# An attention layer on eight cores: maxima of the cross-attention shared by VectorE and ScalarE, feed-forward weights in quarters, new orders

## The chip, the cores and the metric

One Trainium2 chip, all eight of its NeuronCores, each on its own two of the sixteen batch rows; nothing is exchanged between cores. The time is device microseconds of the slowest core for one launch. Cores 0 to 3 lie on one die, 4 to 7 on the other.

## What is computed

One decoder layer in fp32 for x of 16 x 112 x 256 and a context of 16 x 375 x 256, with 16 heads of 16 channels:

```python
x = layernorm(tgt, ln1); q, k, v = split(x @ sa_wqkv)
wei = softmax(masked(q k^T / 16)); result = tgt + (wei v) @ sa_wproj + sa_bproj
xq = layernorm(result, ln2); xs = layernorm(src, ln2)
k2, v2 = split(xs @ ed_wkv); q2 = xq @ ed_wq
wei2 = softmax(q2 k2^T / 16); result = result + (wei2 v2) @ ed_wproj + ed_bproj
h = relu(layernorm(tgt, ln3) @ ff_w1 + ff_b1)
result = result + h @ ff_w2 + ff_b2
```

The softmax subtracts the maximum of each row of scores ahead of the exponential, so each head's scores are made twice: once with the queries on the partitions, to find the maxima, and once transposed, with the negated maxima added by a matmul, for the exponential and the product with the values.

## The kernel before

Each engine runs a list of named steps that is written out by hand in program_steps (line 35). A step stands in the lists of all engines that have a part in it, and each engine goes through its list strictly in order; semaphores hold a step until what it reads is there and what it overwrites has been read. Batch rows are b = 0, 1. In steps of attention u = 0, 1 is the self-attention of b = u, and u = 2, 3 the cross-attention of b = u - 2.

PSUM has eight banks: three "misc" banks, which all projections and transposes use in turn (a step waits until the reader of the step three before it in the list is done); a quad of four banks, xb, for the attention scores; and one, pvb, for the products with the values. The quad is what the change is about. Every step max1, sc1, max2 and sc2 fills all four banks, one for each 32-row group of the array, and the next such step may write banks 0 and 1 (pair 0) and banks 2 and 3 (pair 1) only when the reader of the step before has read that pair (pair_free, line 296).

The steps are:
- mT, keep, xTa, xTv: the mask transposed; matmuls of a constant that keep the array busy; x normalised and turned (xTa is read by ScalarE, xTv by DVE).
- q1, k1, v1: projections of the self-attention (line 584 is the helper that issues these, and also ff1, ff2, k2, v2 and q2). max1(b): scores for the maxima, the mask being put into the quad by ScalarE first (pre); DVE reduces them (line 521).
- nm(u, m): DVE splits the negated maxima into two bf16 parts, TensorE turns them, ScalarE copies them out. sc1(b), sc2(b, q): transposed scores, with the maxima from nm; ScalarE takes the exponential, pair by pair (line 427). pv(u, q, jp): product with the values (line 741). att(u): DVE turns and divides. o3(u): output projection.
- stats1, norm1, stats_s, norm_s, stats2, norm2: layer norms on DVE, with the power of -0.5 on POOL. sT(b, k): context turned; k2(b, m), v2(b, c): its projections. xq, q2: queries of the cross-attention.
- max2(b, m, par): the scores of four heads, 112 x 375 each, one head to a bank (line 696); DVE reduces pair 0, then pair 1, each 112 x 750 elements to 112 x 2 (line 528). There are eight such steps.
- ff1(m), ff2(b, part): feed-forward, in eight and four pieces; DVE adds up the four parts. fin(b): POOL adds them to the result. The store ends it.

```python
for jp in range(2):
    i = V.tensor_reduce(negm[:, BG + b, m * PR + par, 2 * jp:2 * jp + 2], xb[0:T, 2 * jp:2 * jp + 2, 0:S],
                        axis=AX_X, op=ALU.max, negate=True)
    dve.held(i, s_xf, upto(s_xf, (s, jp))).then_inc(s_mx, 1)
```

SP issues all loads on one queue, in the order of its list: x in two halves, vectors, the weights, the context (two transfers for each b), the row biases. The feed-forward weights wf1 and wf2 are one transfer of 1 MB each, and each step of ff1 or ff2 waits for the whole.

## Time and profile before

| | us |
|---|---|
| runs timed, median of 2 | 92.28 (91.78 to 92.77) |
| the profiled execution | 91.4 |
| its span on the slowest core (core 1), first to last instruction | 89.9 |
| spans of cores 0 to 3 | 89.5 to 89.9 |
| spans of cores 4 to 7 | 79.5 to 82.0 |
| TensorE busy on core 1 | 83.3 |
| DVE, ScalarE, POOL busy on core 1 | 50.6, 36.6, 10.2 |

The span counts from the first to the last instruction of one core; the execution's own time has about 1.5 us around it. PE is TensorE's matmuls, PEld its weight loads, DVE VectorE, ACT ScalarE, POOL GpSimd, SP the engine that issues the transfers. An fp32 matmul shows as two records. Matmuls overlap in the array, so in a timeline a line of them can begin ahead of the end of the line before it; the chain of waits counts each stretch once. The granted clock is TensorE's, as a share of 2.4 GHz.

### The profile page before, as it was taken

How to read it: one execution, taken by the hardware profiler on the slowest of the kernel's cores; microseconds unless marked ns; L12 is line 12 of the kernel's file. 1: busy time of each engine (PE TensorE's matmuls, PEld its weight loads, DVE VectorE, ACT ScalarE, POOL GpSimd, SP SyncE). 2: the span in 40 equal slices, each digit the busy share in tenths (PEclk: the TensorE clock that was granted, in tenths of full speed). 3: DMA queues.
4: the chain of work that ended last, by engine and by line, in shares of the span. 5: the costliest groups of instructions: out<-in, count | busy, mean ns of one | idle time of the engine just before them, and what ended most of it. 6: DMA issues, size and time to landing. Idle time of an engine off the chain costs nothing.

```text
span 89.9 us, 1909 instructions; the slowest of 8 cores (79.5 to 89.9 us)
## 1 busy us (share of the span) xinstructions
PE 83.3 (93%) x767; PEld 55.8 (62%) x767; DVE 50.6 (56%) x126; ACT 36.6 (41%) x61; POOL 10.2 (11%) x22
## 2 busy tenths in 40 slices
PE   1998976999999999999999999999999999999960
PEld 0327956889767656846643864466646668769730
DVE  3476759969638157659778831776329012700750
ACT  1405721958799252203052236302371546736000
POOL 5730030900300020000200000000000000030030
PEclk9999998888888888888888888888888888888887
DMA  0879999998000000000000000000000000000003
GB/s 8 109 228 285 308 266 287 270 362 326 31 0 0 7 4 0 0 0 0 7 0 0 0 0 0 0 0 7 0 0 0 0 0 7 0 0 7 0 10 92
DMA packets 2540, 5.89 MB, mean 66 GB/s; under 512 B 442, under 2 KB 890, under 8 KB 2276
## 3 DMA queue, kind: packets, MB, share of 16 engines
q1 hardware_dynamic: 2532, 5.78, 22.5%
q8 instruction: 6, 0.10, 0.5%
q14 instruction: 2, 0.02, 0.1%
HBM read 5.55 MB, written 0.23 MB: 64 GB/s over the span
## 4 chain that ended last, share of the span: by engine, by line
PE 80%; DMA 10%; SPq 4%; DVE 1%; POOLq 1%; issue 1%; DVEq 0%
PE misc L584 40%; DMA wf_sb<-wf 10%; PE xb L696 10%; PE pvb L741 9%; PE xb L716 6%; PE misc L762 4%; SPq L323 3%; PE xb L686 2%; PE misc L630 2%; PE xb L709 2%; PE misc L754 1%; PE xb L676 1%; PE xb L711 1%; PE misc L644 1%; POOLq L149 1%; PE xb L665 1%
## 5 line engine op out<-in xcount | busy, mean ns | idle before, releaser
L528 DVE TENSOR_REDUCE negm<-xb 112x2 f32<-112x750 f32 x16 | 14.3, 934 | 8.1 <-PE xb L696 8.1
L427 ACT ACTIVATE prob<-xb 125x896 f32<-125x896 f32 (+1 forms) x16 | 13.8, 914 | 10.0 <-PE xb L716 7.5
L584 PE MATMUL misc<-wf_sb,hT 128*112 128x256 f32 x32 | 10.3, 454 | 0.0
L696 PE MATMUL xb<-k2t,q2z 32*112 32x375 f32 x64 | 9.7, 603 | 0.0
L584 PE MATMUL misc<-xT,wf_sb 128*128 128x224 f32 x32 | 8.4, 413 | 0.7 <-DMA wf_sb<-wf 0.7
L741 PE MATMUL pvb<-prob,v 125*17 125x112 f32 (+1 forms) x256 | 8.7, 289 | 0.0
L741 PEld LDWEIGHTS pvb<-prob,v 125*17 125x17 f32 (+1 forms) x256 | 6.7, 106 | 2.7 <-issue 2.3
L584 PEld LDWEIGHTS misc<-xT,wf_sb 128*128 128x128 f32 x32 | 6.8, 221 | 2.5 <-issue 2.2
L584 PEld LDWEIGHTS misc<-wf_sb,hT 128*112 128x112 f32 x32 | 5.9, 204 | 3.4 <-issue 2.4
L584 PE MATMUL misc<-wv_sb,xsT 128*125 128x256 f32 x24 | 7.6, 449 | 0.0
L543 DVE STREAM_TRANSPOSE ot<-pvb 128x512 f32<-128x512 f32 x4 | 2.9, 717 | 8.4 <-PE pvb L741 8.4
L584 PE MATMUL misc<-xsT,wk_sb 128*128 128x375 f32 x16 | 7.2, 579 | 0.0
L350 POOL TENSOR_TENSOR rstd<-veps,mhalf 125x3 f32<-125x3 f32 (+2 forms) x5 | 3.5, 708 | 31.4 <-DVE veps L446 31.4
L405 ACT ACTIVATE hT<-misc,vecs 128x224 f32<-128x224 f32 x8 | 3.3, 444 | 8.7 <-PE misc L584 8.7
L590 PE MATMUL xb<-warm 128*128 128x512 bf16 x11 | 4.8, 627 | 1.9 <-DVE warm L457 1.9
L716 PE MATMUL xb<-q2z,k2t 32*125 32x224 f32 x96 | 6.6, 398 | 0.0
L362 POOL TENSOR_TENSOR tb<-tb,fa 112x256 f32<-112x256 f32 x2 | 1.4, 722 | 42.5 <-DVE fa L565 42.5
L565 DVE TENSOR_TENSOR fa<-misc,fa 112x256 f32<-112x256 f32 x6 | 2.5, 423 | 6.1 <-PE misc L584 6.0
L584 PEld LDWEIGHTS misc<-wv_sb,xsT 128*125 128x125 f32 x24 | 5.0, 219 | 1.5 <-issue 0.9
L696 PEld LDWEIGHTS xb<-k2t,q2z 32*112 32x112 f32 x64 | 3.3, 194 | 4.0 <-DVE negm L528 2.2
L716 PEld LDWEIGHTS xb<-q2z,k2t 32*125 32x125 f32 x96 | 5.4, 215 | 0.1
L412 ACT ACTIVATE v<-misc 125x256 f32<-125x256 f32 x6 | 2.3, 384 | 7.2 <-PE misc L584 7.2
(90 smaller groups left out, 109.6 us busy)
## 6 DMA issues: line engine op xcount, KB each, us to landing
...
wk_sb<-wk SPq DMA_DIRECT2D x2, 256.0 KB, 9.3
wq_sb<-wq SPq DMA_DIRECT2D x2, 256.0 KB, 5.2
wv_sb<-wv SPq DMA_DIRECT2D x2, 256.0 KB, 10.7
rowb<-row_bias SPq DMA_DIRECT2D x1, 336.0 KB, 10.2
wpe_sb<-wpe SPq DMA_DIRECT2D x1, 256.0 KB, 14.5
wps_sb<-wps SPq DMA_DIRECT2D x1, 256.0 KB, 14.6
```

What stands on the lines that cost most here:

```text
L323: nc.sync.dma_start(dst, source).then_inc(s_load[s[1]], 16)
L350: i = G.tensor_tensor(rstd[0:rows, w, b, 0:n], veps[0:rows, w, b, 0:n], mhalf[0:rows, 0:n], ALU.pow)
L405: act.held(A(hT[:, m, :], bank[:, 0:NT], ACT.Relu, bias=fbias[m]), *full).then_inc(s_read["act"], 1)
L427: i = A(prob[0:n, slot_of(s, jp), :, :], xb[0:n, 2 * jp:2 * jp + 2, 0:MP * T], ACT.Exp, scale=SCALE)
L528: i = V.tensor_reduce(negm[:, BG + b, m * PR + par, 2 * jp:2 * jp + 2], xb[0:T, 2 * jp:2 * jp + 2, 0:S], axis=AX_X, op=ALU.max, negate=True)
L543: dve.held(V.transpose(ot[:, :, :].rearrange("p x i -> p (x i)"), pvb[:, :]), s_pv, upto(s_pv, pe_od.last("pv", u))).then_inc(s_ot, 1)
L584: i = M(dst, lhs(k), rhs(k), start=(k == 0), stop=(k == n - 1))
L590: i = M(xb[:, n % JJ, :], warm[:, 0:P], warm[:, :], start=True, stop=True)
L696: i = M(xb[0:T, j, 0:S], q2z[b][rows, m, par, :], k2t[b][rows, m, :], start=True, stop=True)
L716: i = M(xb[0:SC, j, r * PR * T:(r + 1) * PR * T], k2t[b][rows, m, c * SC:(c + 1) * SC], q2z[b][rows, m, :, :].rearrange("p r t -> p (r t)" ...
L741: mm = M(pvb[32 * g:32 * g + VW, col:col + T], vals, prob[0:n, slot, jo, at:at + T], start=opens, stop=closes, skip_group_check=True)
L762: i = M(bank[0:T, 0:C], aT[:, k, 0:T], w[:, k, :], start=(k == 0), stop=(k == KT - 1))
```

## The change

The second bank pair of each max2 step is no longer reduced from PSUM by DVE. A new step mc on ScalarE copies it to a new SBUF tile, pairs, and a new step mr on DVE, which may stand later in DVE's list, takes the maxima from there. The next quad step waits for mc, in place of DVE, ahead of its pair 1, and nm of the cross-attention waits for mr too. wf1 and wf2 come in four transfers each, and each ff1 or ff2 step waits for its own quarter alone. x comes in one transfer; its statistics and normalisation are split by b, b = 1 first, with the mask's making put behind them. All five lists are in new orders; mT is behind k1(0) on TensorE, all k2 and two v2 steps are ahead of the first max2, and all sc2 steps behind the last one. The old lists and the tiles' and semaphores' declarations are left out here.

```diff
 def program_steps():
     pe = [
+        ('keep', 0, 14), ('xTa',), ('xTv',), ('k1', 0), ('mT',), ('k1', 1), ('q1', 0), ('q1', 1), ('v1', 1), ('max1', 0), ('sT', 0, 0), ('sT', 0, 1),
+        ('ff1', 3), ('v1', 0), ('v2', 0, 2), ('max1', 1), ('nm', 0, 0), ('ff1', 2), ('k2', 0, 0), ('ff1', 6), ('sc1', 0), ('nm', 1, 0), ('sT', 1, 1),
+        ('v2', 0, 1), ('pv', 0, 0, 0), ('pv', 0, 0, 1), ('k2', 0, 1), ('sc1', 1), ('o3', 0), ('sT', 1, 0), ('pv', 1, 0, 0), ('pv', 1, 0, 1),
+        ('ff1', 4), ('ff2', 1, 1), ('k2', 1, 0), ('xq', 0), ('o3', 1), ('q2', 0), ('k2', 1, 1), ('max2', 0, 0, 1), ('xq', 1), ('ff1', 7),
+        ('max2', 0, 0, 0), ('q2', 1), ('max2', 0, 1, 0), ('v2', 0, 0), ('max2', 0, 1, 1), ('ff1', 1), ('ff1', 0), ('max2', 1, 0, 0), ('v2', 1, 0),
+        ('max2', 1, 0, 1), ('v2', 1, 1), ('max2', 1, 1, 0), ('nm', 2, 1), ('ff2', 1, 3), ('max2', 1, 1, 1), ('nm', 2, 0), ('ff2', 0, 1),
+        ('sc2', 0, 2), ('ff1', 5), ('ff2', 1, 0), ('sc2', 0, 0), ('pv', 2, 2, 1), ('nm', 3, 0), ('v2', 1, 2), ('sc2', 0, 1), ('pv', 2, 2, 0),
+        ('pv', 2, 0, 0), ('pv', 2, 0, 1), ('nm', 3, 1), ('sc2', 1, 0), ('ff2', 0, 2), ('ff2', 0, 3), ('sc2', 1, 1), ('pv', 2, 1, 0), ('pv', 2, 1, 1),
+        ('ff2', 0, 0), ('sc2', 1, 2), ('pv', 3, 0, 1), ('pv', 3, 0, 0), ('pv', 3, 1, 1), ('pv', 3, 1, 0), ('pv', 3, 2, 0), ('pv', 3, 2, 1), ('o3', 2),
+        ('ff2', 1, 2), ('o3', 3),
     ]
     act = [
+        ('xTa',), ('k1', 0), ('mT',), ('pre', 'max1', 0, 0), ('k1', 1), ('pre', 'max1', 0, 1), ('v1', 1), ('sT', 0, 0), ('sT', 0, 1),
+        ('pre', 'max1', 1, 0), ('pre', 'max1', 1, 1), ('ff1', 3), ('v1', 0), ('v2', 0, 2), ('nm', 0, 0), ('pre', 'sc1', 0, 0), ('pre', 'sc1', 0, 1),
+        ('ff1', 2), ('k2', 0, 0), ('ff1', 6), ('sc1', 0), ('nm', 1, 0), ('pre', 'sc1', 1, 0), ('pre', 'sc1', 1, 1), ('sT', 1, 1), ('v2', 0, 1),
+        ('k2', 0, 1), ('sc1', 1), ('sT', 1, 0), ('ff1', 4), ('k2', 1, 0), ('k2', 1, 1), ('mc', 0, 0, 1), ('ff1', 7), ('mc', 0, 0, 0), ('mc', 0, 1, 0),
+        ('v2', 0, 0), ('mc', 0, 1, 1), ('ff1', 1), ('ff1', 0), ('mc', 1, 0, 0), ('mc', 1, 0, 1), ('v2', 1, 0), ('v2', 1, 1), ('mc', 1, 1, 0),
+        ('nm', 2, 1), ('mc', 1, 1, 1), ('nm', 2, 0), ('sc2', 0, 2), ('ff1', 5), ('sc2', 0, 0), ('nm', 3, 0), ('v2', 1, 2), ('sc2', 0, 1),
+        ('nm', 3, 1), ('sc2', 1, 0), ('sc2', 1, 1), ('sc2', 1, 2),
     ]
     dve = [
+        ('stats1', 1), ('stats1', 0), ('norm1', 1), ('norm1', 0), ('mask',), ('xTv',), ('stats_s', 0), ('q1', 0), ('q1', 1), ('norm_s', 0),
+        ('max1', 0), ('nm', 0, 0), ('stats_s', 1), ('max1', 1), ('nm', 1, 0), ('norm_s', 1), ('att', 0), ('o3', 0), ('stats2', 0), ('att', 1),
+        ('norm2', 0), ('ff2', 1, 1), ('xq', 0), ('o3', 1), ('stats2', 1), ('q2', 0), ('norm2', 1), ('max2', 0, 0, 1), ('xq', 1), ('max2', 0, 0, 0),
+        ('mr', 0, 0, 0), ('max2', 0, 1, 0), ('q2', 1), ('mr', 0, 1, 0), ('max2', 0, 1, 1), ('mr', 0, 0, 1), ('max2', 1, 0, 0), ('mr', 0, 1, 1),
+        ('max2', 1, 0, 1), ('nm', 2, 1), ('nm', 2, 0), ('max2', 1, 1, 0), ('mr', 1, 0, 0), ('max2', 1, 1, 1), ('ff2', 1, 3), ('mr', 1, 1, 1),
+        ('ff2', 0, 1), ('mr', 1, 0, 1), ('nm', 3, 0), ('mr', 1, 1, 0), ('ff2', 1, 0), ('nm', 3, 1), ('ff2', 0, 2), ('att', 2), ('ff2', 0, 3),
+        ('ff2', 0, 0), ('att', 3), ('ff2', 1, 2), ('o3', 2), ('o3', 3),
     ]
     pool = [
+        ('stats1', 1), ('stats1', 0), ('stats_s', 0), ('stats_s', 1), ('resid',), ('stats2', 0), ('stats2', 1), ('fin', 0), ('fin', 1),
     ]
     sp = [
+        ('load', 'x'), ('load', 'vecs'), ('load', 'wk1'), ('load', 'src0'), ('load', 'wq1'), ('load', 'wv1'), ('load', 'src1'), ('load', 'wf1_1'),
+        ('load', 'wf2_2'), ('load', 'wv2'), ('load', 'wf1_3'), ('o3', 0), ('load', 'wk2'), ('o3', 1), ('load', 'rowb'), ('load', 'wps'),
+        ('load', 'wq2'), ('load', 'wf1_0'), ('load', 'wpe'), ('load', 'wf2_3'), ('load', 'wf2_0'), ('load', 'wf1_2'), ('load', 'wf2_1'), ('o3', 2),
+        ('o3', 3),
     ]
...
-    NORMS = {"stats1": (0, BG, T), "norm1": (0, BG, T), "stats_s": (1, 3, SC), "norm_s": (1, 3, SC),
+    NORMS = {"stats1": (0, 1, T), "norm1": (0, 1, T), "stats_s": (1, 3, SC), "norm_s": (1, 3, SC),
...
+        pairs = sb("pairs", [T, 2 * MP, 2, S])
...
-        signalled(s_mx, [(t, jp) for t in maxes for jp in range(2)])
+        signalled(s_mx, [(t, jp) for t in maxes for jp in range(1 if t[0] == "max2" else 2)])
+        signalled(s_mc, [("max2",) + t[1:] for t in act_od.of("mc")])
+        signalled(s_mr, dve_od.of("mr"))
...
         def pair_free(engine, i, s, jp):
 
             prev = before_in(quads, s, 1)
-            if prev:
+            if prev and prev[0] == "max2" and jp == 1:
+                engine.held(i, s_mc, upto(s_mc, prev))
+            elif prev:
                 done = s_mx if prev[0] in ("max1", "max2") else s_ex
                 engine.held(i, done, upto(done, (prev, jp)))
...
+            for n in range(FF_PARTS):
+                f = slice(n * FT // FF_PARTS, (n + 1) * FT // FF_PARTS)
+                c = slice(f.start * P, f.stop * P)
+                loads[f"wf1_{n}"] = (wf1_sb[:, :, c], wf1[:, :, c])
+                loads[f"wf2_{n}"] = (wf2_sb[:, f, :], wf2[:, f, :])
...
+                elif kind == "mc":
+                    b, m, par = s[1:]
+                    i = A(pairs[:, MP * b + PR * m + par, :, :], xb[0:T, 2:4, 0:S], ACT.Copy)
+                    act.held(i, s_xf, upto(s_xf, (("max2",) + s[1:], 1))).then_inc(s_mc, 1)
...
                 elif kind == "stats1":
-                    row_stats(s, lambda j: tb[:, j, :], lambda j: (s_load[f"x{j}"], 16))
+                    row_stats(s, lambda j: tb[:, s[1], :], lambda j: (s_load["x"], 16))
                 elif kind == "norm1":
-                    normalise(s, ("stats1",), lambda j: tb[:, j, :], lambda j: xn[:, j, :])
+                    normalise(s, ("stats1", s[1]), lambda j: tb[:, s[1], :], lambda j: xn[:, s[1], :])
...
                 elif kind == "max2":
                     b, m, par = s[1:]
-                    for jp in range(2):
-                        i = V.tensor_reduce(negm[:, BG + b, m * PR + par, 2 * jp:2 * jp + 2], xb[0:T, 2 * jp:2 * jp + 2, 0:S],
-                                            axis=AX_X, op=ALU.max, negate=True)
-                        dve.held(i, s_xf, upto(s_xf, (s, jp))).then_inc(s_mx, 1)
+                    i = V.tensor_reduce(negm[:, BG + b, m * PR + par, 0:2], xb[0:T, 0:2, 0:S], axis=AX_X, op=ALU.max, negate=True)
+                    dve.held(i, s_xf, upto(s_xf, (s, 0))).then_inc(s_mx, 1)
+                elif kind == "mr":
+                    b, m, par = s[1:]
+                    i = V.tensor_reduce(negm[:, BG + b, m * PR + par, 2:4], pairs[:, MP * b + PR * m + par, :, :], axis=AX_X, op=ALU.max, negate=True)
+                    dve.held(i, s_mc, upto(s_mc, ("max2",) + s[1:])).then_inc(s_mr, 1)
...
-                    last = (("max1", u) if u < BG else dve_od.last("max2", u - BG, m), 1)
+                    last = (("max1", u), 1) if u < BG else (dve_od.last("max2", u - BG, m), 0)
                     dve.wait_ge(s_zero, 1)
+                    if u >= BG:
+                        dve.wait_ge(s_mr, upto(s_mr, dve_od.last("mr", u - BG, m)))
                     dve.held(V.tensor_copy(heads[:, :, :, 0], negm[:, u, mps, :]), s_mx, upto(s_mx, last)).then_inc(s_hi, 1)
...
-                        pe.held(i, s_norm, upto(s_norm, ("norm1",)))
+                        pe.held(i, s_norm, upto(s_norm, ("norm1", b)))
...
-                    pe.wait_ge(s_load["wf1"], 16)
+                    pe.wait_ge(s_load[f"wf1_{s[1] * FF_PARTS // FT}"], 16)
...
-                    pe.wait_ge(s_load["wf2"], 16)
+                    pe.wait_ge(s_load[f"wf2_{part}"], 16)
```

## Rows read from the trace of the kernel before

**Rows 1.** The page of the slowest core: span, busy time, busy tenths, DMA rate, chain by line
```profile
span 89.9 us, 1909 instructions; the slowest of 8 cores (79.5 to 89.9 us)
...
PE 83.3 (93%) x767; PEld 55.8 (62%) x767; DVE 50.6 (56%) x126; ACT 36.6 (41%) x61; POOL 10.2 (11%) x22
...
PE   1998976999999999999999999999999999999960
...
GB/s 8 109 228 285 308 266 287 270 362 326 31 0 0 7 4 0 0 0 0 7 0 0 0 0 0 0 0 7 0 0 0 0 0 7 0 0 7 0 10 92
...
PE misc L584 40%; DMA wf_sb<-wf 10%; PE xb L696 10%; PE pvb L741 9%; PE xb L716 6%; PE misc L762 4%; SPq L323 3%; PE xb L686 2%; PE misc L630 2%; PE xb L709 2%; PE misc L754 1%; PE xb L676 1%; PE xb L711 1%; PE misc L644 1%; POOLq L149 1%; PE xb L665 1%
```

**Rows 2.** The view of the cores: span and mean granted clock
```profile
core 5: 82.0 us, clock 0.973
...
die 0 (median of its cores): 89.7 us, clock 0.839
die 1 (median of its cores): 80.2 us, clock 1.000
```

**Rows 3.** Timeline of TensorE, core 1: start us, length us, tile, records, [idle before, releaser]
```profile
8.61 1.78 PE L584 MATMUL misc<-xT,wq_sb 128*128 128x224 f32 x8 [0.44 <-ACT xT L377]
...
12.44 1.11 PE L676 MATMUL xb<-k1t,q1z 32*112 32x112 f32 x32 [0.54 <-ACT k1t L399]
14.26 3.94 PE L584 MATMUL misc<-xT,wf_sb 128*128 128x224 f32 x16 [0.70 <-DMA wf_sb<-wf]
```

**Rows 4.** Chain of waits in order of time, core 1: start us, length us, what
```profile
4.86 9.26 DMA wf_sb<-wf
...
39.06 0.99 PE xb L696 x8
...
54.74 1.11 PE xb L696 x8
...
57.19 1.45 PE xb L696 x6
...
59.23 1.26 PE misc L584 x4
...
66.23 1.61 PE xb L696 x8
...
83.50 1.25 PE misc L762 x4
```

**Rows 5.** Groups of instructions by line and shape: busy us, mean ns | idle before
```profile
L528 DVE TENSOR_REDUCE negm<-xb 112x2 f32<-112x750 f32 x16 | 14.3, 934 | 8.1 <-PE xb L696 8.1
L427 ACT ACTIVATE prob<-xb 125x896 f32<-125x896 f32 x12 | 10.4, 914 | 7.5 <-PE xb L716 7.5
```

**Rows 6.** DMA issues near 2.4 us: KB each, us from issue to landing
```profile
wk_sb<-wk SPq DMA_DIRECT2D x1, 256.0 KB, 4.1
```

**Rows 7.** Timeline of the start, core 1, SP and DVE
```profile
2.44 0.43 SPq L323 DMA_DIRECT2D wk_sb<-wk  x1
...
3.14 0.43 DVE L439 BATCH_NORM_STATS2 stats<-tb 112x6 f32<-112x256 f32 x1 [0.31 <-DMA tb<-x]
...
4.92 0.43 DVE L439 BATCH_NORM_STATS2 stats<-tb 112x6 f32<-112x256 f32 x1 [1.35 <-DMA tb<-x]
...
5.74 0.21 DVE L473 CAST identb<-ident 112x112 bf16<-112x112 f32 x1
...
6.13 0.47 DVE L478 TENSOR_SCALAR maskt<-causal,pad 112x112 bf16<-112x112 f32 x2
...
6.67 0.73 DVE L453 TENSOR_SCALAR xn<-tb,mv,rstd 112x256 f32<-112x256 f32 x2
...
8.21 0.51 DVE L498 TENSOR_SCALAR xT<-misc,vecs 128x224 f32<-128x224 f32 x1 [0.81 <-PE misc L611]
```

**Rows 8.** Timeline of TensorE on core 5
```profile
9.40 3.32 PE L584 MATMUL misc<-xT,wq_sb 128*128 128x224 f32 x8 [1.21 <-DMA wq_sb<-wq]
```

**Rows 9.** Busy time by stretch on core 5: clock, DMA share and GB/s end the row
```profile
10.00:12.00 2.00, 2.00 (x7) 1.82 (x6) 0.62 (x1) 0.65 (x1) 0.00 (x0) 0.50 0.99 303
```

More of the change, by code:

```diff
@@ L597, in _ @@
                     ahead = sum(pe_od.at[t] < pe_od.at[s] for t in miscs)
-                    assert ahead < MISC_BANKS
                     for _ in range(s[2]):
-                        M(misc[ahead][:, 0:KEEP_COLUMNS], warm[:, 0:P], warm[:, 0:KEEP_COLUMNS], start=True, stop=True)
+                        M(misc[ahead % MISC_BANKS][:, 0:KEEP_COLUMNS], warm[:, 0:P], warm[:, 0:KEEP_COLUMNS], start=True, stop=True)
                 if kind in MISC_READER:
```

13 lines of the change are left out of this document (5 added, 8 removed), and 22 rows, old and new, of tables (act, dve, pe).

## The prediction

> **What bounds the kernel now.** I read the page first: TensorE is busy for 83.3 of 89.9 us, and in the busy tenths it stands at 9 from the eighth slice to the last but two, so the end is set by TensorE's own order of work; the chain of waits agrees, with one piece that is not TensorE's, 10% for the feed-forward weight's transfer [rows 1]. The view of the cores comes second: die 0 runs at a granted clock of 0.84 of full speed on average and ends at 89.7 us, die 1 at 1.0 and 80.2 [rows 2]. The time is die 0's, so lengths below are core 1's. Third come the places in which TensorE does not work though work exists; only these can be won, because the change leaves every matmul as it is.
>
> At the start, TensorE's timeline shows two: 0.54 us before the first self-attention maxima (ScalarE has to read k1) and 0.70 us before the first ff1 step, whose releaser is the transfer of the weight wf1 [rows 3]. Together 1.24 us. In the cross-attention, the chain of waits gives a max2 step (four matmuls, eight records) 0.99 us when its banks are free; three of the eight steps take longer, 1.11, 1.45 and 1.61 us [rows 4], an excess of 0.12 + 0.46 + 0.62 = 1.20 us. All that can be removed ahead of the last value product is thus 1.24 + 1.20 = 2.44 us. Behind that product, which ends at 83.5 where the chain goes on with o3 [rows 4], both kernels have the same tail (o3, last ff2, o3, fin, store), which costs the same.
>
> **The change part by part.**
>
> *Start, x in one transfer, statistics in two halves, mask behind them.* The second half of x reached DVE at 4.92 on core 1, the two normalisations ran from 6.67 to 7.40 [rows 7]. The single transfer can land at the first half's time at best (3.14) and at the second's at worst [rows 7]; I take the worst, since its last packets stand where x1's stood. Statistics of half 1, then of half 0 (each 0.43, plus about 0.35 for the two small steps), rstd on POOL, two normalisations of 0.37: the last is ready near 7.6, 0.2 later than now. The mask step now follows: its conversions and additions took from 5.74 to 6.60, 0.86 us, so DVE gets to xTv at 8.45 and has its first output at 8.45 + 0.51 = 8.96 [rows 7]. That looks 0.3 late, but only the second matmul half of k1 needs it; the first half needs ScalarE's output, as q1 does now at 8.61 [rows 3], and covers 0.4 us. So k1 starts near 8.55 and does not stall: 0, with bounds of -0.4 (x early) and +0.35 (cover gone).
>
> *Start, order.* mT is behind k1 and v1(1) stands between q1 and max1. A v1 step is nearly 1 us, more than the 0.54 that max1 waits, and ScalarE's two mask copies are issued between its k1 reads as now: the 0.54 goes. After max1 come sT(0), which needs norm_s(0) on DVE. DVE has that behind two q1 reads; I get 13.8 against TensorE at 14.1. That is what is late next, by nothing or by little.
>
> *Transfers.* wk1 was issued at 2.44 [rows 7] and landed 4.1 later [rows 6], at 6.54, and wf1 at 4.86 + 9.26 = 14.12 [rows 4]; between them wq1, wq2, src0 and wf1 arrive, 256 + 256 + 375 + 1024 = 1911 KB in 7.6 us, 251 KB/us. At this rate the new queue lands src0 at 8.0, wq1 9.1, wv1 10.1, src1 11.6, wf1_1 12.6, wf2_2 13.6, wv2 14.6, wf1_3 15.7, wk2 16.7, wps 19.0, wf1_2 25.2 and wf2_1, the last, at 26.2. TensorE's order needs wq1 at 10.4, wv1 at 12.0, wf1_1 near 15.0, wv2 17.2, wk2 20.8, wf1_3 22.5, wf1_2 33.4, wf2_1 34.4. Every one is in time by 1.3 us or more, so the 0.70 goes too. SP issues 23 transfers in place of 18, at 0.43 us each [rows 7] with little between, so the last is issued near 12, long ahead of its turn, and the output's two come long after. Resid on POOL gets rowb at 18.0 in place of 15.5; its reader is o3(0) near 31.
>
> *Maxima by two engines.* Removed: eight DVE reductions of 112x750 from PSUM at 0.934 us [rows 5]. Added: eight reductions of the same 750 elements from SBUF on DVE (mr) and eight copies of 750 elements on ScalarE (mc). No row shows either. A copy is bounded by the exponential of 896 elements, 0.914 us, and by that in proportion, 0.77 [rows 5]; I take 0.79. For mr the nearest row is the same reduction from PSUM; I take 0.9, with 0.77 (the elements alone) and 1.8 (twice it) as bounds. The Trainium skill, in "VectorE: DVE Perf Modes", section on the TRN2 errata, tabulates a PSUM source at 120 + N cycles and an SBUF source at 58 + N, which would make mr an estimated 0.84 us; by it the sum below stays what it is.
>
> What the split buys is when the banks come free. Today the second pair is free two reductions after the quad is written, 1.78 us (where that is too long, the chain has its longer pieces [rows 4]); afterwards pair 0 is free after one reduction and pair 1 after one copy, both within 0.95 us. Between two max2 steps the new order puts at least one step of ff1 (0.985, a quarter of four steps' 3.94 [rows 3]), q2, v2 or ff2 (1.26 [rows 4]). So each quad finds its banks free, provided DVE does not put a mr ahead of the reduction that frees pair 0. It does so four times; the closest is max2(0,1,1), where I get DVE done at 47.8 and TensorE there at 48.0. With ScalarE the closest is sc2(0,1): banks free at 66.4, TensorE there at 66.5.
>
> DVE's load: from the first max2 to the last nm of batch 1 I have 22.9 us, with 16 reductions (14.7), xq, q2, four nm and three ff2 reads (together 4.2), 18.9 us. Its slack is 4.0 us, or 0.5 per mr. DVE alone is the fuller engine there; ScalarE, which gets the copies on top, has eight of them (6.3 us) among reads of 0.35 to 0.45.
>
> *Scores late.* All six sc2 now follow the last max2. ScalarE needs 2 x 0.914 = 1.83 us per sc2 [rows 5]; between them TensorE has 2.2, 1.8, 1.7, 2.3 and 2.3 us of other steps (ff1, ff2, v2, and pv at about 0.5, 9% of 89.9 us over 16 steps [rows 1]). Two gaps are short by 0.05 to 0.13, and the second bank pair is needed later than the first. I charge 0.15 us for all such close meetings.
>
> **Sum.** 1.24 + 1.20 - 0.15 = 2.3 us. The last value product ends at 81.2 in place of 83.5, the span goes from 89.9 to 87.6, and the profiled execution from 91.4 to 89.1. The runs shown have a median of 92.28, 0.9 above the profiled one; with the same difference the new time is 90.0 us, 2.5% less. About 2% is what a measurement of this kernel can tell from no change, so this is just beyond it.
>
> **The rivals.**
>
> *Only part of it is won.* DVE and ScalarE meet TensorE within 0.1 to 0.3 us at half a dozen places; were each of six to cost 0.2 us, 1.2 of the 2.3 is lost: 91.2 us. For it: the small margins above. Against it: each miss gives later engines room to catch up.
>
> *The clock falls at the start.* On core 5 TensorE waited 1.21 us for wq1 and then took 3.32 us for the two q1 steps that take 1.78 on core 1 [rows 3, 8]; this stretch ran at a granted clock of 0.50 [rows 9], the lower of the two levels, 1.2 GHz, and the core ended at 82.0 against 80.2 for its die [rows 2]. The new order has mT no longer ahead of k1 and TensorE idle before the transposes and after them, some 0.3 and 0.35 us; if one core of die 0 falls the same way, 1.8 us come back: 90.0 + 1.8 = 91.8. Against it: wk1 stands third in the queue, and the 14 keep-warm matmuls stay.
>
> *The quarter transfers are slow; this one ends slower than before.* The feed-forward weights come as eight pieces of 256 KB, half of them in rows of 1 KB per partition. In the second slice, with x and vecs in small rows, 109 GB/s moved, where later slices have 228 to 362 [rows 1]. At 109 GB/s a piece takes 2.4 us instead of 1.0; eight such put wf2_1 at 26.2 + 11.2 = 37.4, 3.0 us behind ff2(1,1), where TensorE, in its fixed order, stands still: 90.0 + 3.0 = 93.0. It decides from about 2.0 us a piece, where the 8.2 us of lead are used up. Against it: wk1, wq1 and wq2 of 256 KB come in the slices of 228 to 308 [rows 1]. The Trainium skill, in "DMA: Bandwidth & Descriptors", section Bandwidth, advises batches of 1 MiB or more for 75% of the peak, which is this rival's rule and speaks against the quarters; the slices named show no such loss at 256 KB.
>
> *DVE becomes the bound.* If mr costs more than 0.9 + 0.5 = 1.4 us, the nm steps, and sc2 behind them, wait. At 1.8 us each it is 8 x 0.4 = 3.2 us: 93.2, also slower than before. For it there is only that no row shows a reduction from SBUF of this size.
>
> **How the numbers follow.** The forecast, 90.0, has 0.60; part of it, 91.2, 0.20; the clock, 91.8, 0.10; the transfers, 93.0, 0.05; DVE, 93.2 and up, 0.05. Faster by over 2% is below 90.4: the forecast and little else, 0.60. Slower by over 2% is above 94.1 and needs one of the last two at a price beyond the one given, or with the clock: 0.07. The rest, 0.33, is within 2%. The range: everything won, x early too (2.44 + 0.4), and a run 0.5 below the median (the runs shown spread by that much) give 88.9, rounded to 88.8; upward it takes in the clock's case with the same spread, 92.3.
>
> **What would show it.** Right: the first ff1 has no wait for a transfer; max1 has none for k1; all eight max2 pieces of the chain are 0.99 us; mc near 0.79, mr near 0.9; last pv ends near 81; granted clock of die 0 still 0.81. Wrong: a wait for wf or wq on TensorE, a stretch at 0.5 near 9 us on die 0, waits of sc2 for prob or nmT over 0.3 us in all, mr over 1.4 us, or k1 starting after 9.0.

## The result, and the profile after

The changed kernel takes 85.14 us (median of 12 executions, 79.87 to 89.21); the kernel before, timed beside it, 91.80 (10 executions, 91.42 to 93.64). The median of 85.14 is the time of no execution: six of the twelve took 79.87 to 81.80 us, with no core fallen to a clock of 0.81, and six took 88.47 to 89.21, with one pair of cores or more fallen; the median lies halfway between the two groups. The ratio given by the measurement is 0.874, with a 95% interval of 0.867 to 0.881 (the ratio of the medians is 0.927): it is taken over the executions near each kernel's fastest, which for the changed kernel are of the first group, while the kernel before, with no execution under 91.42, had none of that kind in this series. The forecast was 90.0 us, in a range of 88.8 to 92.3. What was forecast of the order of work came nearly as written; what was taken as given, the granted clock, did not stay.

The page of the slowest core after (core 4), from an execution of the first group; its last line is the chain of waits, by line of kernel.py:

```profile
span 78.4 us, 1936 instructions; the slowest of 8 cores (76.5 to 78.4 us)
...
PE 71.3 (91%) x767; PEld 47.9 (61%) x767; DVE 48.7 (62%) x127; ACT 42.2 (54%) x69; POOL 10.4 (13%) x23
...
PE   0997799999996699999999999999999999999950
...
PEclk9999999999999999999999999999999999999999
...
PE misc L606 40%; PE pvb L762 9%; PE xb L717 9%; PE xb L737 6%; DMA tb<-x 5%; PE xb L697 3%; PE misc L783 2%; PE xb L730 2%; PE xb L707 2%; PE misc L651 2%; PE misc L775 2%; PE xb L732 1%; DVE stats L457 1%; POOLq L152 1%; DVE ot L565 1%
```

Against [rows 1], the weight's transfer is gone from the chain, and TensorE, still the bound, is busy for 12 us less with the same 767 matmul records. A change that leaves every matmul as it is can't do that by order: the row PEclk stands at 9 to the end. The view of the cores says the same of all eight, where die 0 had 0.839 before [rows 2]:

```profile
core 3: 76.7 us, clock 1.000
core 4: 78.4 us, clock 0.998
...
die 0 (median of its cores): 76.9 us, clock 1.000
die 1 (median of its cores): 77.5 us, clock 1.000
```

So two things have to be told apart: what the order saves at one clock, and the clock. In every execution's list of cores the clock falls by pairs, cores 0 and 1, 2 and 3, 4 and 5, 6 and 7: both cores of a pair go to 0.81 or neither does. In the traces the fall comes 12 to 14 us after the start, but for one pair, cores 4 and 5 of e3 below, where it comes between 18.5 and 19; no traced core came back from it to 1.0. Three more pairs without a trace have mean clocks of 0.851 to 0.886, where an early fall gives about 0.84; a later fall would explain them. One of them is the changed kernel's. The table has the medians of core spans, at 1.0 over cores with a mean clock of at least 0.99, at 0.81 over those with about 0.84, and counts every execution whose cores are listed (for the changed kernel one more than the twelve timed):

| | clock 1.0 | clock 0.81 | pairs fallen | executions with no pair fallen |
|---|---|---|---|---|
| before, beside the first four experiments | 80.1 | 89.8 | 80 of 116 | 0 of 29 |
| changed kernel | 77.0 | 86.9 | 8 of 52 | 7 of 13 |

At one clock the change saves 3.1 us (at 1.0) and 2.9 us (at 0.81), where 2.3 was forecast. The rest, 8 to 10 us in the executions in which no pair falls (by the two groups of times, and by the spans), is the clock.

The two new operations and the reduction left on PSUM, from the groups of instructions after (busy us, mean ns, idle before):

```profile
L422 ACT ACTIVATE pairs<-xb 112x750 f32<-112x750 f32 x8 | 6.4, 796 | 5.5 <-PE xb L717 5.5
L545 DVE TENSOR_REDUCE negm<-xb 112x2 f32<-112x750 f32 x8 | 7.5, 938 | 2.4 <-PE xb L717 2.1
...
L549 DVE TENSOR_REDUCE negm<-pairs 112x2 f32<-112x750 f32 x8 | 7.4, 925 | 0.0
```

The copy was put at 0.79 and takes 0.796; the maxima from SBUF were put at 0.9 and take 0.925, nearly as long as the PSUM reduction's 0.938 (0.934 before, [rows 5]). The Trainium skill, in "VectorE: DVE Perf Modes", section on the TRN2 errata, would have made the SBUF reduction an estimated 0.84; the trace differs, and the measurement decides.

### The profile page after: what moved, and what is told of

Read it like the earlier page. It is cut to its first block, busy times and chain, and to the rows that moved or that the text cites. A ratio compares the mean times of both kernels' runs of the same rounds, so it can differ in the third digit from the quotient of the medians.

```text
span 78.4 us, 1936 instructions; the slowest of 8 cores (76.5 to 78.4 us)
## 1 busy us (share of the span) xinstructions
PE 71.3 (91%) x767; PEld 47.9 (61%) x767; DVE 48.7 (62%) x127; ACT 42.2 (54%) x69; POOL 10.4 (13%) x23
## 4 chain that ended last, share of the span: by engine, by line
PE 80%; DVE 6%; DMA 5%; issue 3%; POOLq 1%; POOL 1%; ACT 1%; DVEq 0%
PE misc L606 40%; PE pvb L762 9%; PE xb L717 9%; PE xb L737 6%; DMA tb<-x 5%; PE xb L697 3%; PE misc L783 2%; PE xb L730 2%; PE xb L707 2%; PE misc L651 2%; PE misc L775 2%; PE xb L732 1%; DVE stats L457 1%; POOLq L152 1%; DVE ot L565 1%
## 5 line engine op out<-in xcount | busy, mean ns | idle before, releaser
L422 ACT ACTIVATE pairs<-xb 112x750 f32<-112x750 f32 x8 | 6.4, 796 | 5.5 <-PE xb L717 5.5
L545 DVE TENSOR_REDUCE negm<-xb 112x2 f32<-112x750 f32 x8 | 7.5, 938 | 2.4 <-PE xb L717 2.1
L606 PE MATMUL misc<-wf_sb,hT 128*112 128x256 f32 x32 | 8.3, 388 | 0.0
L762 PEld LDWEIGHTS pvb<-prob,v 125*17 125x17 f32 (+1 forms) x256 | 5.6, 97 | 3.5 <-issue 3.2
L364 POOL TENSOR_TENSOR rstd<-veps,mhalf 112x1 f32<-112x1 f32 (+1 forms) x6 | 4.0, 674 | 27.6 <-DVE veps L464 27.6
L549 DVE TENSOR_REDUCE negm<-pairs 112x2 f32<-112x750 f32 x8 | 7.4, 925 | 0.0
L717 PE MATMUL xb<-k2t,q2z 32*112 32x375 f32 x64 | 7.2, 519 | 0.0
L606 PEld LDWEIGHTS misc<-xT,wf_sb 128*128 128x128 f32 x32 | 5.6, 190 | 1.3 <-issue 1.0
L606 PE MATMUL misc<-xsT,wk_sb 128*128 128x375 f32 x16 | 5.8, 486 | 0.0
L416 ACT ACTIVATE k2t<-misc 128x375 f32<-128x375 f32 x4 | 1.9, 480 | 5.3 <-PE misc L606 5.3
```

Source lines behind the costliest of these rows:

```text
L364: i = G.tensor_tensor(rstd[0:rows, w, b, 0:n], veps[0:rows, w, b, 0:n], mhalf[0:rows, 0:n], ALU.pow)
L422: i = A(pairs[:, MP * b + PR * m + par, :, :], xb[0:T, 2:4, 0:S], ACT.Copy)
L545: i = V.tensor_reduce(negm[:, BG + b, m * PR + par, 0:2], xb[0:T, 0:2, 0:S], axis=AX_X, op=ALU.max, negate=True)
L549: i = V.tensor_reduce(negm[:, BG + b, m * PR + par, 2:4], pairs[:, MP * b + PR * m + par, :, :], axis=AX_X, op=ALU.max, negate=True)
L606: i = M(dst, lhs(k), rhs(k), start=(k == 0), stop=(k == n - 1))
L717: i = M(xb[0:T, j, 0:S], q2z[b][rows, m, par, :], k2t[b][rows, m, :], start=True, stop=True)
```

## The experiments

What was run are variants of the kernel before (B) and of the changed kernel (A), each beside runs of B on the same chip. How often pairs fall differs from series to series, so the last column is B's count beside that variant; A itself was not run again beside them. Pairs in one execution are not independent draws; the executions without any fall are counted too. The diffs show the parts of the lists and of the code in which the change lies, not whole lines of them.

| kernel | us, median (range) | pairs fallen | executions with none | spans at 1.0 / 0.81 | B's pairs |
|---|---|---|---|---|---|
| e1, B, waits filled | 91.90 (91.61 to 92.80) | 33 of 48 | 0 of 12 | 80.1 / 89.9 | 80 of 116 |
| e2, B, quarters | 91.53 (91.22 to 92.43) | 33 of 52 | 0 of 13 | 80.4 / 89.5 | 80 of 116 |
| e3, B, copied pairs | 91.46 (91.02 to 92.78) | 42 of 52 | 0 of 13 | 79.5 / 89.2 | 80 of 116 |
| e4, A, no copies | 90.93 (82.57 to 91.47) | 5 of 32 | 3 of 8 | 80.0 / 89.4 | 80 of 116 |
| e5, B, dense filling | 92.18 (92.05 to 92.49) | 21 of 24 | 0 of 6 | 80.3 / 90.1 | 36 of 44 |
| e6, A, wait put back | 80.75 (79.98 to 90.28) | 1 of 24 | 5 of 6 | 78.1 / 88.6 | 36 of 44 |
| e7, A, old x | 88.95 (80.91 to 89.49) | 7 of 32 | 2 of 8 | 77.0 / 87.2 | 36 of 44 |
| e8, B, ff1 ahead of max1 | 99.39 (98.48 to 100.72) | 24 of 32 | 0 of 8 | none / 94.6 (one core) | 36 of 44 |
| e9, B, new start | 92.39 (83.94 to 93.56) | 9 of 28 | 1 of 7 | 80.9 / 90.5 | 39 of 44 |
| e10, B, new loads | 91.78 (84.98 to 92.21) | 4 of 24 | 2 of 6 | 80.7 / 90.2 | 39 of 44 |
| e11, B, both | 91.23 (82.10 to 91.64) | 5 of 24 | 2 of 6 | 80.5 / 89.3 | 39 of 44 |
| e12, A, old start | 83.75 (82.90 to 90.65) | 1 of 24 | 5 of 6 | 79.2 / 88.8 | 39 of 44 |
| e13, B, new start, no wait | 82.25 (82.15 to 91.25) | 1 of 24 | 5 of 6 | 80.2 / 89.6 | 15 of 44 |
| e14, B, k1 first | 84.18 (82.23 to 92.85) | 2 of 24 | 4 of 6 | 80.2 / 89.5 | 15 of 44 |
| e15, B, mT later | 82.21 (82.07 to 82.46) | 0 of 24 | 6 of 6 | 80.3 / none | 15 of 44 |
| e16, A, old start, no wait | 89.74 (81.48 to 90.18) | 14 of 32 | 1 of 8 | 77.7 / 87.9 | 15 of 44 |
| e17, A, mT first | 88.60 (79.89 to 88.85) | 10 of 24 | 1 of 6 | 77.0 / 87.0 | 28 of 44 |
| e18, B, mT later, again | 82.28 (82.11 to 83.92) | 0 of 32 | 8 of 8 | 80.2 / none | 28 of 44 |

### Parts of the change, one at a time

**e1, the two waits at the start filled with light matmuls.**

```diff
-        ('k1', 1), ('max1', 0), ('ff1', 4)
+        ('k1', 1), ('fill', 1, 12), ('max1', 0), ('fill', 2, 16), ('ff1', 4)
```

> The kernel before, with 12 and 16 keep-busy matmuls put into TensorE's two waits of the start (ahead of max1(0) and of the first ff1); nothing else moves. Theory 1 (the granted clock of 0.81 is set off by TensorE stopping and starting again within the first 14 us): with the waits filled, the granted clock stays at 1.0 on all cores in about half of the executions, as it does in the changed kernel, and those take about 82 us; the others stay near 91.5. Theory 2 (it is the large transfers): the clock falls in every execution as before and the time stays 91.5 within 0.5. Theory 3 (it is how much dense work TensorE has done by then): a little denser, so the clock falls in every execution.

The ratio is 0.999 (0.995 to 1.003), and pairs fall as often as in B. Waits of TensorE that are filled with light work are not what lets the clock fall.

**e2, the feed-forward weights in quarters, in their old place in the queue.**

```diff
-        ('load', 'wf1'),
+        ('load', 'wf1_2'), ('load', 'wf1_0'), ('load', 'wf1_3'),
...
-                    pe.wait_ge(s_load["wf1"], 16)
+                    pe.wait_ge(s_load[f"wf1_{s[1] * FF_PARTS // FT}"], 16)
```

> The kernel before, with wf1 and wf2 in four transfers each, in the place of the one, quarters in the order of their use; TensorE's order is kept. The first ff1 waits for 256 KB and not for 1 MB, so its wait of 0.70 us goes (the quarter lands about 3 us sooner): at equal granted clock 0.5 to 0.8 us less, 91.0 us at 0.81. Theory 2 (the large transfers set off the lower clock): clock 1.0 on all cores in half of the executions or more, 81 to 82 us. Theories 1 and 3: the clock falls in every execution, or nearly.

The ratio is 0.997 (0.992 to 1.002), the span at 0.81 is 0.3 us shorter, and pairs fall as often. The quarters by themselves bring less than the wait that they remove (0.46 to 0.70 us on the cores at 0.81 of the profile before), and nothing of the clock.

**e3, only the second pair's copy and its maxima in SBUF, in the old order.**

```diff
+                    i = A(pairs[:, MP * b + PR * m + par, :, :], xb[0:T, 2:4, 0:S], ACT.Copy)
...
+                    i = V.tensor_reduce(negm[:, BG + b, m * PR + par, 2:4], pairs[:, MP * b + PR * m + par, :, :], axis=AX_X, op=ALU.max, negate=True)
```

> The kernel before, with only the second bank pair's copy on ScalarE and its maxima from SBUF (each mr right behind its max2, each mc behind the ScalarE step that stood there); all else kept. My sum: the three long max2 pieces shrink where DVE ends them last, 0.5 to 0.9 us of the 1.20 (two are ended by the exponential, which stays): 90.7 to 91.2 us at a clock of 0.81. Rival, that the orders and not the split make the difference in the cross-attention: no change beyond 0.3 us. For the clock all theories expect nothing, as this lies behind the first 38 us: 0.81 in every execution.

The ratio is 0.996 (0.989 to 1.002), the spans are 0.6 us shorter at either clock, and the pairs fall no less often than before. Of the three long max2 pieces [rows 4] the split mends one: on core 6, at 0.81, the piece of 1.45 us is down to 0.99, and those of 1.11 and 1.62 stay. These two do not wait for DVE. Each follows a sc2 step, and its last matmuls begin only when ScalarE's exponentials of that step are done; on core 1 of the profile before, TensorE waits 0.7 us in all for them, in two places. The exponentials there (start us, length us):

```profile
53.03 1.73 ACT L427 ACTIVATE prob<-xb 125x896 f32<-125x896 f32 x2 [1.93 <-PE xb L716]
...
65.02 1.73 ACT L427 ACTIVATE prob<-xb 125x896 f32<-125x896 f32 x2 [0.93 <-PE xb L716]
```

Their excess, 0.12 + 0.62 = 0.74 us of the 1.20, could thus only go with the order, which puts all sc2 behind the last max2.

**e4, the changed kernel without the split: both pairs reduced from PSUM by DVE.**

```diff
-            if prev and prev[0] == "max2" and jp == 1:
-                engine.held(i, s_mc, upto(s_mc, prev))
-            elif prev:
+            if prev:
```

> The changed kernel with all its orders and transfers, but both bank pairs of max2 reduced by DVE from PSUM, without mc and mr. If the split is what lets the max2 steps follow each other this closely, TensorE waits at each of them: two reductions take 1.78 us and the steps between them give 1.0 to 1.3, so 0.5 to 0.8 us for each of seven steps, 3.5 to 5.5 us more than the changed kernel at equal clock. Rival (orders alone do it): less than 1 us more. The clock, if it is decided by what happens ahead of 14 us: 1.0 on all cores in about half of the executions, as in the changed kernel; if by the density of the cross-attention: in more of them, as TensorE has more gaps.

The spans grow by 3.0 us at 1.0 and by 2.5 at 0.81, less than expected. The chain of waits of core 1, at 0.81 here, shows the place (start us, length us, what):

```profile
40.05 0.99 PE xb L715 x8
...
42.36 1.59 PE xb L715 x8
...
45.22 1.04 PE xb L715 x8
...
47.53 1.60 PE xb L715 x8
```

Every second max2 step waits some 0.6 us for its banks, and the four later ones repeat that (0.99, 1.65, 0.99, 1.59): 2.5 us in all, the whole loss. So the new order, which puts the eight steps close together, would without the split give back nearly all that it wins (80.0 and 89.4 us against B's 80.1 and 89.8); it is the split that makes it pay. The clock's falls stay at the changed kernel's rate, 5 of 32 pairs, so they hang neither on the copies nor on the maxima.

**e5, the wait ahead of max1 filled with dense work (a k1 step's matmuls once more), and e6, the changed kernel with that wait put back.**

```diff
-        ('k1', 1), ('max1', 0), ('ff1', 4)
+        ('k1', 1), ('fill', 1), ('max1', 0), ('ff1', 4)
```

> The kernel before, with one k1 step made a second time into a spare bank, right ahead of max1(0): TensorE's wait of 0.54 us there is filled with the same dense fp32 work as around it (its product is not read). In the runs so far the clock falls by pairs of cores, 80 of 116 pairs with the kernel before and 8 of 52 with the changed kernel, and the traces put the fall inside max1(0). Theory 1b (the step from waiting to max1 on both cores of a pair sets it off, and light filler was not enough): few pairs fall, 10 to 30%, and the time is near 82 in some executions. Theory 4 (the start's x, statistics and mask), theory 5 (which projection comes first): 60 to 75% of the pairs, 91.5 to 92.5 us.

```diff
-        ('q1', 1), ('v1', 1), ('max1', 0), ('sT', 0, 0)
+        ('q1', 1), ('max1', 0), ('v1', 1), ('sT', 0, 0)
```

> The changed kernel, with v1(1) behind max1(0) and not ahead of it on TensorE, so that max1 waits for DVE's read of q1 (about 0.7 us), as in the kernel before. Theory 1b: 60 to 75% of the pairs fall to 0.81, and nearly every execution is near 88.5 us. Theories 4 and 5: 10 to 20% of the pairs, as in the changed kernel, 79.5 to 81 us where none falls. At equal clock: up to 0.3 us more, as v1 still fills the later wait.

Both speak against the wait ahead of max1: filled in B, 21 of 24 pairs fall; put back in A, 1 of 24. At 1.0, e6's span is 1.1 us longer than the changed kernel's, where 0.3 at most was expected.

**e7, the changed kernel with x in two loads, its statistics together and the mask's steps ahead of the normalisation.**

```diff
-        ('stats1', 1), ('stats1', 0), ('norm1', 1), ('norm1', 0), ('mask',), ('xTv',)
+        ('stats1',), ('mask',), ('norm1',), ('xTv',)
...
-        ('load', 'x'),
+        ('load', 'x0'), ('load', 'x1'),
```

> The changed kernel with x in two transfers, its statistics and normalisation in one step each and the mask made ahead of the normalisation, as in the kernel before; TensorE's order stays. Theory 4: 60 to 75% of the pairs fall. Theories 1b and 5: 10 to 20%, as in the changed kernel. At equal clock all expect no change beyond 0.4 us, as I worked this part out at 0 with bounds of -0.4 and +0.35.

The spans, 77.0 and 87.2, are those of the changed kernel within 0.3 us: the new handling of x costs and brings about nothing, as forecast. Of the clock it says little: 7 of 32 pairs fall, near the changed kernel's 8 of 52, but in 6 of 8 executions against its 6 of 13.

**e8, B with four ff1 steps ahead of max1(0).** It asks whether the first maxima, which TensorE takes at the moment of the fall, cause it.

```diff
-        ('k1', 1), ('max1', 0), ('ff1', 4), ('ff1', 0), ('ff1', 7), ('ff1', 2), ('max1', 1)
+        ('k1', 1), ('ff1', 4), ('ff1', 0), ('ff1', 7), ('ff1', 2), ('max1', 0), ('max1', 1)
```

> The kernel before, with the first four ff1 steps ahead of max1(0): TensorE now waits about 2.3 us for the weight wf1 after k1, then does 4 us of dense work, and max1(0) follows without a wait. Theory 1b in its wide form (any restart into dense work): pairs fall at the first ff1, near 14.3 us, in 60% or more. Theory 1b in its narrow form (only max1, whose four row groups run at once, after a wait): the first fall is at max1(0) near 18.3, and in few pairs, as no wait stands ahead of it. Time at 0.81: 92.5 to 94, as the wait is longer.

24 of 32 pairs fall, at the same moment, although TensorE has nothing to do there. The stretches of core 3 (the stretch, its length, then TensorE's busy us with its records; the clock is the third number from the end):

```profile
12.00:13.00 1.00, 0.00 (x0) 0.00 (x0) 0.34 (x4) 0.00 (x0) 0.55 (x1) 0.89 0.85 275
13.00:14.00 1.00, 0.00 (x0) 0.00 (x0) 0.00 (x0) 0.00 (x0) 0.31 (x1) 0.81 0.99 273
14.00:20.00 6.00, 5.47 (x24) 4.75 (x28) 0.00 (x0) 0.45 (x1) 1.95 (x2) 0.63 1.05 296
```

The clock falls between 12 and 13 us with TensorE idle. So the matmuls of that moment are not the cause; that it lies ahead of them is inferred, and the later runs tried it. The wait for the weight, over 2 us long, costs more than expected, since behind it the clock stands at the lower level, 0.5, for some time (0.63 is the mean of the last stretch); 99.4 us were the price.

### The start: order, loads, and waits that got in the way

**e9, the changed kernel's start in B; e10, its first loads in B; e11, both; e12, A with B's start.**

```diff
-        ('mT',), ('keep', 0, 14), ('xTa',), ('xTv',), ('q1', 0), ('q1', 1), ('k1', 0), ('k1', 1), ('max1', 0),
+        ('keep', 0, 14), ('xTa',), ('xTv',), ('k1', 0), ('mT',), ('k1', 1), ('q1', 0), ('q1', 1), ('max1', 0),
...
-        ('xTv',), ('q1', 0), ('q1', 1), ('stats_s', 0), ('max1', 0),
+        ('xTv',), ('stats_s', 0), ('q1', 0), ('q1', 1), ('max1', 0),
```

> The kernel before with the start's order of the changed kernel and nothing else: TensorE takes k1 ahead of q1 and mT behind k1(0), ScalarE the same, VectorE stats_s(0) ahead of q1; the loads stay. Theory 5 (the order of the work ahead of 12 us sets how often a pair of cores falls to 0.81): 10 to 25% of the pairs fall in place of 70 to 80%, and the executions without any take 82 us, a median of 82 to 90. Theory 6 (the order of the loads sets it) and the rival that both are needed: 70 to 80% fall, 91.5 to 92.5 us. At equal clock both expect 80 and 89.8 within 0.5.

```diff
-        ('load', 'wk1'), ('load', 'wq1'), ('load', 'wq2'), ('load', 'src0'), ('load', 'wf1'),
+        ('load', 'wk1'), ('load', 'src0'), ('load', 'wq1'), ('load', 'wf1'), ('load', 'wq2'),
```

> The kernel before with src0 loaded ahead of wq1 and wq2 behind wf1, and nothing else. Theory 6 (load order): 10 to 25% of the pairs fall, a median of 82 to 90 us. Theory 5 (order of the work): 70 to 80% fall, and the wait for wf1 at the first ff1 is about 0.4 shorter, as wf1 comes one transfer of 256 KB earlier in the queue: 91 to 92.3 us.

> The kernel before with both: the start's order of work and the load order of the last two runs. Theories 5 and 6 and the rival that it takes both: 10 to 25% of the pairs fall, a median of 82 to 90 us. If 70 to 80% fall here too, the cause lies elsewhere in the changed kernel: in x as one load with it, or behind max1.

```diff
-        ('keep', 0, 14), ('xTa',), ('xTv',), ('k1', 0), ('mT',), ('k1', 1), ('q1', 0), ('q1', 1), ('v1', 1),
+        ('mT',), ('keep', 0, 14), ('xTa',), ('xTv',), ('q1', 0), ('q1', 1), ('k1', 0), ('k1', 1), ('v1', 1),
...
-        ('norm1', 1), ('norm1', 0), ('mask',), ('xTv',), ('stats_s', 0), ('q1', 0), ('q1', 1),
+        ('mask',), ('norm1', 1), ('norm1', 0), ('xTv',), ('q1', 0), ('q1', 1), ('stats_s', 0),
```

> The changed kernel with the start's order of before: mT first, q1 ahead of k1, the mask steps of VectorE ahead of norm1, q1 ahead of stats_s(0); its loads stay as changed. Theory 5: 70 to 80% of the pairs fall in place of 10 to 25%, a median of 88.5 to 90 us. Theory 6 and the rival that it takes both: theory 6 expects 10 to 25% and 80 to 88 us, the rival 70 to 80%. At equal clock 77 and 86.9 within 0.7, as wq1 comes behind src0 and q1 may wait up to 1 us for it.

In all four the pairs fell less often than B's 39 of 44, whatever was changed, so none of them decides: each had also brought a new wait. TensorE's timelines of core 2 in e9 and in e10 (the wait stands in brackets, with its releaser):

```profile
13.38 1.05 PE L676 MATMUL xb<-k1t,q1z 32*112 32x112 f32 x32 [1.62 <-DVE q1z L508]
```

```profile
9.82 1.75 PE L584 MATMUL misc<-xT,wq_sb 128*128 128x224 f32 x8 [2.04 <-DMA wq_sb<-wq]
```

In e9, and in e11 with it (0.92 us on core 2), TensorE waits for q1, which DVE reads only after its wait at stats_s(0) for src0 (1.6 us in e9); in e10 wq1 comes behind src0; in e12 the wait for wq1 is 1.5 us on core 2. The experiments were confounded, and the next four were made without those waits.

**e13, as e9's first hunk, with DVE's old order. e14, of that only k1 ahead of q1. e15, only mT behind the first projection. e16, as e12 with wq1 loaded ahead of src0.** The diffs of e14, e15 and, for its load order, e16:

```diff
-        ('mT',), ('keep', 0, 14), ('xTa',), ('xTv',), ('q1', 0), ('q1', 1), ('k1', 0), ('k1', 1),
+        ('mT',), ('keep', 0, 14), ('xTa',), ('xTv',), ('k1', 0), ('k1', 1), ('q1', 0), ('q1', 1),
```

```diff
-        ('mT',), ('keep', 0, 14), ('xTa',), ('xTv',), ('q1', 0), ('q1', 1), ('k1', 0), ('k1', 1),
+        ('keep', 0, 14), ('xTa',), ('xTv',), ('q1', 0), ('mT',), ('q1', 1), ('k1', 0), ('k1', 1),
```

```diff
-        ('load', 'wk1'), ('load', 'src0'), ('load', 'wq1'), ('load', 'wv1'),
+        ('load', 'wk1'), ('load', 'wq1'), ('load', 'src0'), ('load', 'wv1'),
```

> As e9, but VectorE keeps its order of before, so that TensorE doesn't wait for q1: k1 ahead of q1, mT behind k1(0) on TensorE and ScalarE, loads as before. Theory 5 (the order of TensorE's work ahead of 12 us sets the rate): 10 to 30% of the pairs fall, a median of 82 to 90 us. Theory 7 (in e9 to e12 it was a wait of TensorE of 1 to 2.6 us ahead of the maxima that lowered the rate, not the order): 70 to 90%, 91.5 to 93 us.

> The kernel before with the two k1 steps ahead of the two q1 steps on TensorE and ScalarE, and nothing else; mT stays first. If the swap of k1 and q1 is the part that counts: 10 to 30% of the pairs fall. If it is the place of mT, or theory 7: 70 to 90%, 91.5 to 93 us.

> The kernel before with mT behind q1(0) in place of first, on TensorE and ScalarE, and nothing else. If the place of mT is the part that counts: 10 to 30% of the pairs fall. If it is the swap of k1 and q1, or theory 7: 70 to 90%, 91.5 to 93 us.

> As e12, the changed kernel with the start's order of before, but with wq1 loaded ahead of src0, so that q1 has no wait for it. Theory 5: 70 to 90% of the pairs fall, 88.5 to 90 us. Theory 7, which says that the start of before falls when it has no wait: the same 70 to 90%. If 0 to 30% fall, neither holds, and the cause lies in what the changed kernel has besides: v1(1) and x in one load with it, or less moved by the DMAs in the first 14 us (wv1 in place of wq2, wf1 in quarters).

This chip let B's pairs fall less often (15 of 44, though in 9 of its 11 executions). Still the order shows: with the old start the changed kernel falls again, 14 of 32 pairs and 7 of 8 executions (e16; its core 1, which fell in the profile, has no wait for wq1; its neighbour core 0, which fell too, has one of 0.82 us, and core 4, which did not fall, one of 1.17), and with the new start the kernel before seldom does (e13, 1 of 6 executions). In these two runs the falls go with the order of the start, not with what else was changed. e15 had none; e14 left two parts possible, at 2 of 6 executions.

**e17, the changed kernel with mT first again, and the mask's steps of DVE ahead of norm1, on which it waits; k1 stays ahead of q1. e18, e15 once more.**

```diff
-        ('keep', 0, 14), ('xTa',), ('xTv',), ('k1', 0), ('mT',), ('k1', 1),
+        ('mT',), ('keep', 0, 14), ('xTa',), ('xTv',), ('k1', 0), ('k1', 1),
```

> The changed kernel with mT first again on TensorE and ScalarE, and with the mask steps of VectorE ahead of norm1, on which mT waits; k1 stays ahead of q1, the loads stay. Theory 8 (mT ahead of the first projection is what brings the falls, whichever of k1 and q1 comes first): the pairs fall about as often as in the kernel before of the same call, a median of 86 to 90 us. The rival (each of the two edits is enough to keep the clock up, as e14 and e15 showed them): at most a quarter of the pairs, below half of what the kernel before has, a median of 79 to 86.

> As e15, the kernel before with mT behind q1(0), once more, since chips differ in how often pairs fall (the kernel before had .69 to .89 on two chips and .34 on the third, that of e13 to e16). If the place of mT alone keeps the clock up: below a third of the share of pairs that the kernel before has in this call, a median of 82 to 86 us. If e15's 0 of 24 came from the chip alone: the same share as the kernel before, 91 to 93 us.

On a chip where B falls in all 11 executions, mT moved alone gave 0 of 32 pairs; with e15, 0 of 14 executions against 20 of 22 of B beside them. The ratio of e18 to B is 0.891 (0.885 to 0.898), for moving two small transposes. In the kernel before, the place of mT on TensorE and ScalarE is thus shown to change how often the clock falls. With mT first again, the changed kernel had falls in 5 of 6 executions, 10 of 24 pairs, against 6 of 13 and 8 of 52 in its own series, timed apart. Since k1 is still ahead of q1 in e17, that swap by itself does not keep the clock up; why e14, with the same swap and mT first in B, had only 2 of 24 stays open. The mask's steps on DVE moved with mT in e17, and e7, in which they stood ahead of the normalisation and mT later, had 7 of 32 pairs in 6 of 8 executions; so for the changed kernel e16 and e17 point to mT, but do not show it alone.

TensorE's start in e18, on core 2, and in e17, on core 2, whose clock falls:

```profile
1.88 4.84 PE L590 MATMUL xb<-warm 128*128 128x512 bf16 x11 [1.88 <-DVE warm L457]
6.53 0.61 PE L600 MATMUL misc<-warm 128*128 128x64 bf16 x14
7.57 0.60 PE L611 MATMUL misc<-ident,xn 112*128 112x112 f32 x4 [0.43 <-DVE xn L453]
8.60 1.02 PE L584 MATMUL misc<-xT,wq_sb 128*128 128x224 f32 x4 [0.44 <-ACT xT L377]
9.46 0.27 PE L747 MATMUL misc<-identb,maskt 112*112 112x112 bf16 x2
9.57 0.98 PE L584 MATMUL misc<-xT,wq_sb 128*128 128x224 f32 x4
10.54 1.75 PE L584 MATMUL misc<-xT,wk_sb 128*128 128x224 f32 x8
```

```profile
6.52 0.39 PE L768 MATMUL misc<-identb,maskt 112*112 112x112 bf16 x2
6.71 0.95 PE L621 MATMUL misc<-warm 128*128 128x64 bf16 x14
7.47 0.75 PE L632 MATMUL misc<-ident,xn 112*128 112x112 f32 x4
8.66 1.78 PE L606 MATMUL misc<-xT,wk_sb 128*128 128x224 f32 x8 [0.44 <-ACT xT L391]
10.28 1.68 PE L606 MATMUL misc<-xT,wq_sb 128*128 128x224 f32 x8
11.79 1.03 PE L606 MATMUL misc<-wv_sb,xT 128*112 128x256 f32 x4
```

Beside what else the two kernels differ in (k1 or q1 first, v1), the reader is to see three differences: in e17 mT stands ahead of the last warm-up matmuls; there the four projections run as one unbroken stretch from 8.66, while in e18 mT stands between the first and the second; and in e18 TensorE waits 0.43 us ahead of the transposes of x. The third is not needed, for core 1 of e15 has no such wait and did not fall either. Which of the first two counts was not tried, and both together are not enough in the changed kernel: in e7, core 4 has mT between the two k1 projections and none at the warm-up, and it fell at 13 us:

```profile
8.69 1.02 PE L606 MATMUL misc<-xT,wk_sb 128*128 128x224 f32 x4 [0.44 <-ACT xT L391]
9.55 0.27 PE L768 MATMUL misc<-identb,maskt 112*112 112x112 bf16 x2
9.65 0.98 PE L606 MATMUL misc<-xT,wk_sb 128*128 128x224 f32 x4
...
core 4: 87.3 us, clock 0.840
```

So the place of mT sets odds; by what it does so stays open.

## Why the prediction was wrong, by its own steps

**The failed step** is the one that stands second in it: that die 0 runs at 0.81, so "the time is die 0's", and that afterwards the "granted clock of die 0" is "still 0.81". All lengths were taken at that clock, as if it were a property of the cores. The clock comes out anew in each execution, by pair, and the order of TensorE's and ScalarE's first 12 us changes the odds. B had, beside all experiments together, 198 of 292 pairs at 0.81, so nearly every execution had one, and its slowest core was near 90 us; the changed kernel had 8 of 52, and 7 of its 13 executions had none. The move of mT was costed by its place in the order, at 0, and named once more as a risk to the clock; it alone takes B from 91.92 to 82.28 us (e18), and the changed kernel's executions without a fall take about 80. That the median came out at 85.14 is the luck of the draw: one fall more or less among the twelve executions would have put it near 88.5 or 81.

**The clock as a rival** was looked for on the wrong side: a core falling to 0.5 as core 5 did [rows 8, 9]. In the changed kernel's profile core 5 did wait 0.50 us for wq1, which the transfer estimate had landing 1.3 us early, and stayed at 1.0.

**The terms at one clock** can be read off e17, whose core 3 runs the changed kernel's work at 0.81. Its chain of waits:

```profile
40.40 0.99 PE xb L717 x8
...
42.71 0.99 PE xb L717 x8
...
44.96 0.99 PE xb L717 x8
...
47.22 0.98 PE xb L717 x8
...
50.26 0.99 PE xb L717 x8
...
52.51 0.99 PE xb L717 x8
...
54.77 0.99 PE xb L717 x8
...
57.09 0.99 PE xb L717 x8
...
69.17 0.55 PE xb L730 x4
...
77.85 2.88 PE pvb L762 x96
```

- *Maxima, 1.20 us*: right in size, in part for another cause. All eight pieces are 0.99 or less, where [rows 4] had 1.11, 1.45 and 1.61. The prediction put all three down to DVE's two reductions; that held for the middle one, 0.46, and the other two, 0.74, had waited for ScalarE's exponentials and went with the order (e3).
- *Start, 1.24 us*: right in kind. No wait for a feed-forward weight and none of max1 for k1 is left on any core of the profile after; the waits removed differed by core (0.5 to 1.5 us for wf1 on seven of them), and the forecast took core 1's.
- *Close meetings, 0.15 us*: right at this clock. The first sc2 matmuls take 0.55 in place of 0.39 at one of the six, 0.16. At 1.0 it was too little: in the profile after, three of the six take 0.41, 0.52 and 0.62 in place of 0.34, 0.53 in all.
- *Sum, 2.3 us*: the last value product ends at 80.73 on this core against 81.2 forecast and 83.50 before [rows 4], so 2.8; the spans give 2.9. The missing 0.5 was not isolated; part of it may be that more work, v1(1) among it, now runs before the clock falls.
- *The way to the median*, 0.9 over the profiled execution's own time, was too much: where a pair fell, the changed kernel's executions took 88.5 to 89.2 us, against 89.1 forecast for an execution and 90.0 for the median. So at the clock that it assumed the forecast was near; that clock was in half of the timed executions.

**The other rivals.** Slow quarter transfers: against it, no wait for any of the eight in the profile after. DVE as the bound: it needed over 1.4 us for a reduction from SBUF; it is 0.925. Only part won: not so.

At 1.0 no experiment has shorter spans than the changed kernel's 77.0 us; e7 and e17, which are that kernel with another start, equal them. By the median, which the falls decide, six are below its 85.14: e6 with 80.75, e15, e13, e18, e12 and e14. As the changed kernel was not run beside them, these medians do not rank them.
